# Halves of x2 transposed by DMA instead of TensorE, with the logits at the end of TensorE's step and routing and scatters one step later

### Which function is being tuned?

```python
x = layernorm(x + attn(x))                 # sigmoid(x @ gate_w.T + b) * exclusive decay scan of (x @ B_w.T @ C_w.T)
x = layernorm(x + xattn(x, ctx))           # softmax(Sim) attention, feats @ W_qv + b_qv; this x is "x2" in the kernel
logits = x @ router_w.T + experts_bias
rw, sel = top_k(logits, 2); rw = softmax(rw)
moe = sum over the 2 chosen e of rw_e * (silu(x @ w1_e) * (x @ w3_e)) @ w2_e
shared = (silu(x @ sw1) * (x @ sw3)) @ sw2
return layernorm(x + moe + shared)
```

### What does the change do?

The eight f16 transposes of a pair move from TensorE to eight DMA transposes SBUF to SBUF, issued by SyncE; ScalarE's copy and the PSUM bank of the transposes go. The logits stand at the end of TensorE's step, in bank 1. Routing on DVE and the ranks come a step later (d = i - 4), at the start of DVE's step, and the scatters too (i - 6). The pipeline has one more step. The store of x2T is issued one step after its transposes.

```diff
-        x2T_ps = bank(1).bitcast(F16)
-        lg_ps = bank(3)[...]; rank_ps = bank(3)[...]; total_ps = bank(3)[...]
+        lg_ps = bank(1)[...]; rank_ps = bank(1)[...]; total_ps = bank(1)[...]
-        STEPS = range(-1, NP + 3)
+        STEPS = range(-1, NP + 4)
 # SyncE, first in each step
+                if real(d):
+                    sp.wait_ge(xlo_s, d + 1)
+                    wait(sp, lg_mm, d - 1)
+                    wait(sp, x2T_out[d % 2], 16 * turn(d, 2))
+                    row = xrow[d % 4][:, :, 0:D].bitcast(F16)
+                    for s in range(2):
+                        for k in range(2 * DC):
+                            sp.dma_start(x2T[d % 2][:, (k * 2 + s) * P:(k * 2 + s + 1) * P], row[:, s, k * P:(k + 1) * P], transpose=True) \
+                                .then_inc(x2T_in[d % 2], 16)
+                if real(e):
+                    sp.wait_ge(x2T_in[e % 2], 128 * turn(e, 2) + 128)
+                    sp.dma_start(x2Td[e], x2T[e % 2]).then_inc(x2T_out[e % 2], 16)
...
-                if real(d):
-                    sp.wait_ge(x2T_s, d + 1)
-                    sp.dma_start(x2Td[d], x2T[d % 2]).then_inc(x2T_out[d % 2], 16)
 # GpSimd
-            for i in range(-1, NP + 5):
-                a, c, e = i, i - 2, i - 5
+            for i in range(-1, NP + 6):
+                a, c, e = i, i - 2, i - 6
 # ScalarE
-                if real(d):
-                    act.wait_ge(x2T_mm, d + 1)
-                    wait(act, x2T_out[d % 2], 16 * turn(d, 2))
-                    wait(act, lg_mm, d - 1)
-                    s_.copy(x2T[d % 2], x2T_ps).then_inc(x2T_s, 1)
 # DVE: the routing block (L781 to L809), unchanged inside, moves from behind the first
 # statistics to the start of the step, as route(d)
-                a, b, c, d = i, i - 1, i - 2, i - 3
+                a, b, c, d = i, i - 1, i - 2, i - 4
+                if real(d):
+                    route(d)
 # TensorE
                 if real(a):
                     pe.wait_ge(xT_in[a % 2], 16 * turn(a, 2) + 16)
-                    wait(pe, lg_s, i - 3)
-                    wait(pe, place_s, (i - 3) // 2)
-                    wait(pe, count_s, (i - 3) // 2)
...
-                if real(d):
-                    pe.wait_ge(xlo_s, d + 1)
-                    wait(pe, x2T_s, d)
-                    row = xrow[d % 4][:, :, 0:D].bitcast(F16)
-                    for s in range(2):
-                        for k in range(2 * DC):
-                            last = tr(x2T_ps[:, (k * 2 + s) * P:(k * 2 + s + 1) * P], row[:, s, k * P:(k + 1) * P], ident_h[:, :])
-                    last.then_inc(x2T_mm, 1)
...
-                if real(d):            # after cum
-                    pe.wait_ge(x2T_s, d + 1)
-                    ... logits ...
+                if real(e) and e % 2:  # after cum; e = i - 4
+                    ... ranks and totals, moved here from behind pc ...
...
-                if real(d) and d % 2:  # after pc
-                    ... ranks and totals ...
+                if real(d):            # after pc
+                    pe.wait_ge(x2T_in[d % 2], 128 * turn(d, 2) + 128)
+                    pe.wait_ge(rw_s, 2)
+                    wait(pe, lg_s, d)
+                    wait(pe, place_s, d // 2)
+                    wait(pe, count_s, d // 2)
+                    ... logits ...
```

More of the change, by code:

```diff
@@ L91, in build @@
         x1T_ps = bank(0)
-        x2T_ps = bank(1).bitcast(F16)
         gate_ps = bank(2).rearrange("p (s n) -> p s n", s=2)
         bp_ps = bank(3).rearrange("p (s n) -> p s n", s=2)
-        lg_ps = bank(3)[:, 0:2 * E].rearrange("p (s e) -> p s e", s=2)
-        rank_ps = bank(3)[:, 32:32 + 4 * E].rearrange("p (s e) -> p s e", s=4)
-        total_ps = bank(3)[:, 96:96 + E]
+        lg_ps = bank(1)[:, 0:2 * E].rearrange("p (s e) -> p s e", s=2)
+        rank_ps = bank(1)[:, 32:32 + 4 * E].rearrange("p (s e) -> p s e", s=4)
+        total_ps = bank(1)[:, 96:96 + E]
         cum_ps, hqT_ps = bank(4), bank(4)
@@ L247, in build @@
         x2_out = [sem(f"x2_out{i}") for i in range(2)]
+        x2T_in = [sem(f"x2T_in{i}") for i in range(2)]
         x2T_out = [sem(f"x2T_out{i}") for i in range(2)]
@@ L261, in build @@
         wsc_s, whi_s, wlo_s = sems("wsc_s whi_s wlo_s")
[L263 to L266, removed]
+        bp_mm, gate_mm, sim_mm, cum_mm, lg_mm, aT_mm, rank_mm, qv_mm, hq_mm, pc_mm, x1T_mm, hc_mm = sems(
+            "bp_mm gate_mm sim_mm cum_mm lg_mm aT_mm rank_mm qv_mm hq_mm pc_mm x1T_mm hc_mm")
+        th_s, aexp_s, aT_s, verow_s, x1_s, hqT_s, x1T_s, x2_s, xhi_s, qT_s = sems(
+            "th_s aexp_s aT_s verow_s x1_s hqT_s x1T_s x2_s xhi_s qT_s")
         bpw_s, nsmax_s, vcol_s, gated_s, rinv_s, anorm_s, bn1_s, mv1_s, lg_s, m8_s, i8_s, idx_s, oh_s, ohb_s, xmeta_s = sems(
@@ L372, in _ @@
             for i in STEPS:
-                b, c, d = i - 1, i - 2, i - 3
+                c, d, e = i - 2, i - 3, i - 4
+                if real(d):
[10 more added lines that the diff above has]
+                    sp.dma_start(x2Td[e], x2T[e % 2]).then_inc(x2T_out[e % 2], 16)
                 if real(i) and real(i + 2):
@@ L430, in _ @@
             sp.wait_ge(wlo_s, UNITS)
-            sp.wait_ge(x2T_s, NP)
             for i in range(2):
@@ L556, in _ @@
             for i in STEPS:
-                a, b, c, d = i, i - 1, i - 2, i - 3
+                a, b, c = i, i - 1, i - 2
                 if i >= 0:
@@ L750, in stats, with route @@
                 last.then_inc(mv_s, 1)
+            def route(d):
+                dve.wait_ge(lg_mm, d + 1)
+                wait(dve, i8_s, d)
+                v.scalar_tensor_tensor(out=lg[:, :, :], in0=lg_ps, scalar=1 / WSCALE,
+                                       in1=ebias_sb[:, :].unsqueeze(1).to_broadcast([P, 2, E]),
+                                       op0=ALU.mult, op1=ALU.add).then_inc(lg_s, 1)
+                dve.wait_ge(lg_s, d + 1)
+                for s in range(2):
+                    last = v.max(top2[:, 2 * d + s, :], lg[:, s, :])
+                last.then_inc(m8_s, 1)
+                dve.wait_ge(m8_s, d + 1)
+                for s in range(2):
+                    last = v.max_index(i8[:, d % 2 * 2 + s, :], top2[:, 2 * d + s, :], lg[:, s, :])
+                last.then_inc(i8_s, 1)
+                if d % 2:
+                    h = d // 2
+                    dve.wait_ge(i8_s, d + 1)
+                    v.tensor_copy(idxf[:, :, :], i8[:, :, 0:TOPK]).then_inc(idx_s, 1)
+                    dve.wait_ge(idx_s, h + 1)
+                    v.tensor_tensor(oh[:, :, :, :].rearrange("p s k e -> p (s k) e"),
+                                    iota8[:, :].unsqueeze(1).to_broadcast([P, 4 * TOPK, E]),
+                                    idxf[:, :, :].rearrange("p s k -> p (s k)").unsqueeze(2).to_broadcast([P, 4 * TOPK, E]),
+                                    ALU.is_equal).then_inc(oh_s, 1)
+                    for k in (2 * h % 4, 2 * h % 4 + 1):
+                        wait(dve, row_out[k], 64 * (h // 2))
+                    v.tensor_copy(xrow4[h % 2][:, :, D + 1], idxf[:, :, 0])
+                    v.tensor_scalar(xrow4[h % 2][:, :, D].bitcast(U32), place0[:, :], float(4 * L * TOPK * h), None, ALU.add) \
+                        .then_inc(xmeta_s, 1)
+                    dve.wait_ge(oh_s, h + 1)
+                    v.tensor_tensor(ohb[:, :, :], oh[:, :, 0, :], oh[:, :, 1, :], ALU.add).then_inc(ohb_s, 1)
             for i in STEPS:
-                a, b, c, d = i, i - 1, i - 2, i - 3
+                a, b, c, d = i, i - 1, i - 2, i - 4
+                if real(d):
+                    route(d)
                 if real(a):
@@ L780, in _ @@
                     stats(two(x1pre), bn1, bn1_s, mv1, mv1_s, a)
-                if real(d):
[L782 to L786, removed]
-                    for s in range(2):
[L788 to L793, removed]
-                if real(d) and d % 2:
[L795 to L809, removed]
                 if real(b):
@@ L995, in _ @@
             for i in STEPS:
-                a, b, c, d = i, i - 1, i - 2, i - 3
+                a, b, c, d, e = i, i - 1, i - 2, i - 3, i - 4
                 def bias(dst, which):
@@ L1052, in _ @@
                     mm(cum_ps, tri[:, :], bpw, start=True, stop=True).then_inc(cum_mm, 1)
-                if real(d):
-                    pe.wait_ge(x2T_s, d + 1)
[L1055 to L1063, removed]
+                if real(e) and e % 2:
+                    h = e // 2
+                    pe.wait_ge(ohb_s, h + 1)
+                    wait(pe, place_s, h)
+                    wait(pe, count_s, h)
+                    mm(rank_ps, tri_b[:, :], ohb[:, :, :], start=True, stop=False)
+                    for k in range(3):
+                        mm(rank_ps[:, k + 1:4, :], ones_b[:, :], ohb[:, k:k + 1, :].to_broadcast([P, 3 - k, E]),
+                           start=False, stop=k == 2)
+                    for k in range(4):
```

(11 more changed lines are left out.)

### What does the profiler show before the change?

One profiled execution on the slowest core, in us unless ns is written; L12 is line 12 of the kernel. 1 busy time (PEld: TensorE's weight loads), 2 busy tenths in 40 slices (PEclk: granted clock), 3 DMA queues, 4 the chain that ended last, 5 costly groups with the idle time before them and its releaser, 6 DMA issues.

```text
span 1510.3 us, 34539 instructions
## 1 busy us (share of the span) xinstructions
PE 1408.6 (93%) x11590; PEld 1211.9 (80%) x11591; DVE 868.5 (58%) x1970; ACT 688.9 (46%) x1136; POOL 612.0 (41%) x883
## 2 busy tenths in 40 slices
PE   2799999999999997789999999999999997999995
PEld 1587777777777886578888888888888886888885
DVE  3467677776777664544444444444444444776667
ACT  0466655566555543234444444444444442444443
POOL 0346666666666554302222222222222223444444
PEclk9799999999999998899999999999999999999998
DMA  7344454455544421411212121212121223555553
GB/s 201 91 135 149 149 165 150 148 156 146 165 151 131 127 95 61 134 49 58 69 56 70 56 69 56 69 57 68 56 69 57 68 84 133 169 168 164 165 175 119
DMA packets 119374, 168.35 MB, mean 111 GB/s; under 512 B 13932, under 2 KB 79090, under 8 KB 119282
## 3 DMA queue, kind: packets, MB, share of 16 engines
q1 hardware_dynamic: 97522, 122.97, 28.2%
q0 software_dynamic: 13056, 35.80, 6.1%
q10 hardware_dynamic: 8704, 8.39, 1.6%
HBM read 101.93 MB, written 65.18 MB: 111 GB/s over the span
## 4 chain that ended last, share of the span: by engine, by line
PE 58%; POOL 22%; issue 14%; DMA 2%; DVE 2%; SPq 1%; ACT 1%; POOLq 0%; DVEq 0%
PE ps L1125 35%; PE ps L1189 13%; POOL expert_rows L497 8%; PE ps L1143 5%; POOL wall L487 3%; POOL nrm L469 3%; POOL area L514 2%; POOL area L506 2%; PE ps L1176 2%; POOL nrm L473 1%; POOL nrm L466 1%; POOL nrm L471 1%; PE ps L1018 1%; DMA area<-in_wunits 1%; PE ps L1024 0%
## 5 line engine op out<-in xcount | busy, mean ns | idle before, releaser
L1125 PE MATMUL ps<-area,wall 128*128 128x256 f16 x4992 | 578.1, 274 | 12.6 <-DVE area L887 7.0
L1125 PEld LDWEIGHTS ps<-area,wall 128*128 (+1 forms) x4992 | 486.4, 98 | 71.4 <-issue 11.6
L1189 PE MATMUL ps<-wall,area 128*128 x1728 | 200.5, 273 | 3.3 <-DVE area L929 1.1
L932 DVE SCALAR_TENSOR_TENSOR area<-area,ps 128x1024 f32<-128x1024 f32 x72 | 87.9, 1221 | 200.2 <-ACT area L659 200.1
L1189 PEld LDWEIGHTS ps<-wall,area 128*128 128x128 f16 x1728 | 167.5, 98 | 27.4 <-issue 8.2
L524 POOL TENSOR_TENSOR dest<-second,area 128x2 uint32<-128x2 uint32 x72 | 13.9, 193 | 402.4 <-ACT area L655 366.0
L529 POOL DMA_INDIRECT expert_out<-area,dest x144 | 139.9, 972 | 82.9 <-POOL dest L524 52.2
L651 ACT CAST area<-area 128x1024 f16<-128x1024 f32 x72 | 75.2, 1045 | 174.7 <-DVE area L926 174.7
L497 POOL DMA_INDIRECT expert_rows<-area,posr x128 | 126.1, 985 | 36.7 <-issue 35.7
L659 ACT ACTIVATE area<-ps 128x1024 f32<-128x1024 f32 x72 | 73.7, 1024 | 141.9 <-PE ps L1125 141.9
L929 DVE TENSOR_TENSOR area<-area 128x1024 f16<-128x1024 f32 x72 | 88.2, 1225 | 81.2 <-ACT area L651 81.2
(11 more groups left out here) (161 smaller groups left out, 2265.2 us busy)
## 6 DMA issues: line engine op xcount, KB each, us to landing
area<-expert_rows SPq DMA_DIRECT2D x72, 258.0 KB, 2.8
area<-expert_out SPq DMA_DIRECT2D x64, 256.0 KB, 4.1
area<-in_wunits SPq DMA_DIRECT2D x54, 256.0 KB, 2.9
area<-in_xT SPq DMA_DIRECT2D x32, 256.0 KB, 3.0
area<-in_x SPq DMA_DIRECT2D x32, 256.0 KB, 2.8
area<-in_cT SPq DMA_DIRECT2D x32, 256.0 KB, 3.4
area<-in_ctxt SPq DMA_DIRECT2D x32, 256.0 KB, 3.0
x_rows<-area SPq DMA_DIRECT2D x32, 256.0 KB, 2.1
```

The costliest lines, as they stand in the source:

```text
L932: v.scalar_tensor_tensor(out=tthg, in0=tthg, scalar=1.0, in1=g_ps, op0=ALU.add, op1=ALU.mult).then_inc(thg_s, 1)
L1125: last = mm(acc_ps[:, hch * TR:(hch + 1) * TR], wunit(e, w * DC + ch, pw, hch * P, (hch + 1) * P), xT[:, at:at + TR], start=ch == 0 and k ...
L1189: last = mm(ty_ps[:, h, :], thT[c.slot(2)][:, pa, at:at + P], wdown(ec, hch, pw), start=hch == 0 and k == 0, stop=hch == HC - 1 and k == 2)
```

### How fast was the old version?

| | |
|---|---|
| median of 3 runs | 1513.52 us |
| profiled execution, its own time | 1512.1 us |
| its span | 1510.3 us |
| PE, PEld busy | 1408.6 us (93%), 1211.9 us (80%) |
| DVE, ACT, POOL busy | 868.5, 688.9, 612.0 us |
| 60 to 560 us: PE busy | 136.8 of 140, 192.9 of 200, 156.8 of 160 us |
| 560 to 620 us: PE busy | 41.9 of 60 us |
| chain that ended last, by engine | PE 58%, POOL 22%, issue 14%, DMA 2% |
| same chain, the largest lines | L1125 35%, L1189 13%, L497 (scatters) 8% |

### What happened to the run time?

Change in run time: +1.6%.

| | before | after |
|---|---|---|
| median | 1513.39 us (4 runs) | 1536.82 us (4 runs, 1533.06 to 1544.11) |
| ratio, 95% interval | | 1.0163 (1.012 to 1.0206) |
| profiled execution, its span | 1512.1 us, 1510.3 us | 1544.11 us, 1542.3 us |
| PE, DVE, ACT, POOL busy | 1408.6, 868.5, 688.9, 612.0 us | 1430.2, 828.8, 658.2, 615.7 us |
| one middle step (mean of 28) | 17.06 us | 17.69 us |

The change made the kernel slower by 1.6%, with an interval from 1.2 to 2.1%. The profiled execution is the slowest of the four. Its span is 32.0 us longer, and five marks in TensorE's program say where.

What follows compares the result with a forecast made beforehand. Two loops, TensorE's and GpSimd's, were taken to set the 17.05 us middle step almost together. Savings of 20 and 8 us against 5 us of drain gave 1513.5 - 28 + 5 = 1490, predicted as 1491 us, range 1474 to 1550.

Steps and rivals of the forecast that it cites:

- GpSimd's wait for the statistics of x2: GpSimd's loop, steps with scatters and weight cuts: its 1.08 us wait mostly vanishes, 0.9 us over about 22 middle steps, 20 us.
- where the prediction took 0.9: Saving per step: 0.9 us over about 22 middle steps, and about 0.9 us in some 9 steps elsewhere.
- where it took 28: Total step saving before the drain: 20 us from middle steps plus 8 us from steps without scatters and at the end.
- The 0.40 us that the prediction also took out: TensorE's step: the wait for ScalarE's copy, 0.40 us, goes along with eight transposes of 0.61 us.
- They have about 12 us between the low halves and the logits' new place, so anything up to 1.2 us each is hidden: Eight DMA transposes before the logits: no row prices one, but up to 1.2 us each is hidden.
- The rival that was priced: SyncE's queue: some 2 us per transpose, 19.5 us steps, about 1585 us; chance given only for slower overall, 0.30.
- The drain, forecast at 5 us net: After the last pairs: places follow eight DMA transposes, one more pair of scatters; 5 us after the earlier qv's return.

### Why was the prediction wrong?

The forecast was 1491 us with a range from 1474 to 1550, and faster with a chance of 0.62; measured were 1536.8 us, 1.6% slower. The time lies in the range, on the other side.

**The main cause.** The change put the logits near the end of TensorE's step, and TensorE now stands there in about every other step, for one of two reasons: the last of the eight DMA transposes is late (up to 1.3 us), or DVE has not yet counted the ranks made in this same step (0.77 us). Behind these waits the granted clock falls to its lower level for a while, and that costs more than the waits: over the 28 middle steps 14.5 us of waits and 32.6 us of slower matmuls, worked out from each step's idle time and mean clock. Either wait is enough to keep the kernel slower. With the wait for the count alone taken away (ranks in another PSUM bank) it took 1531.7 us; with the wait for the low halves' transposes alone taken away (logits from the high half only) 1525.8 us; with both taken away 1490.9 us, 1.5% faster than before (ratio 0.9854, 0.9838 to 0.9871), although SyncE still issued all eight transposes.

**That the work taken from TensorE and ScalarE lets the multiplies slip ahead of GpSimd, and GpSimd's wait for the statistics of x2 goes: right as a mechanism.** DVE's pair of multiplies went from 3.10 to 0.48 us in one middle step (one multiply from 0.79 to 0.29 us in the median). Without the two waits the mean middle step is 16.01 us against 17.06, which is 1.05 us less where the prediction took 0.9, and over 28 steps 29.6 us where it took 28. Of these, 16.1 us are work that TensorE no longer does and 13.5 us are its waits for the multiplies. The 0.40 us that the prediction also took out, the wait for ScalarE's copy, had stood before a weight load, and the matmuls had not waited there: worth nothing. It is the DMA transposes that bring the gain, and not the new order: with the new order, TensorE's own transposes and no wait at the logits the multiplies still took 3.11 us, the step 17.27 us and the kernel 1525.9 us. That the kernel without waits met the forecast of 1491 us is in part luck, since its drain cost 7.6 us where 5 were forecast.

**"They have about 12 us between the low halves and the logits' new place, so anything up to 1.2 us each is hidden": the step that failed first.** The 12 us were read off a step of 17.05 us (12.5 by the trace), and the same prediction shortened that step by about 1 us; the logits also stand ahead of x1's transposes now and hold up the next low halves. In the kernel with no wait at the logits the gap is 10.8 to 11.1 us. Eight transposes hold SyncE's queue for 10.0 to 11.7 us (median of one: 1.23 us), and the last lands 1.15 us after that, so they need 11.2 us at least and 12.9 at most. They can never be hidden in the step that the change was to give. Nor does a late one find slack in the next step: the next pair's transposes start when GpSimd has written its low halves, and these stand behind ScalarE's x2 and copy of x1, TensorE's transposes of x1, and so the logits. In one round of the kernel after, transposes and landing took 12.3 us, logits to low halves 3.6 and the low halves 1.2, together 17.15 us. With the fastest transposes a round takes 16.3 us, the length that several steps have when only the wait for DMA is left. The rival that was priced, 2 us each and a queue that can't keep up, did not happen: in the kernel after SyncE began within 0.03 us of the low halves in every step.

**The wait for the count was not seen at all.** It stands in the diff: ranks and totals move ahead of the logits in the same step, and the logits keep `wait(pe, count_s, d // 2)`. In the kernel before that wait named work of the step before and is not among TensorE's waits in the trace; after, DVE counts only behind its copy of the 2x2 product, and TensorE stands 0.77 us. The Trainium skill, page "PSUM — Partial Sum Buffer", section "PSUM bank collisions raise a hardware error", says that two engines must not touch one bank in the same partitions at once, even at other addresses; that is why the wait can't simply be left out, and why moving the ranks to another bank removes it. No run here had such a collision.

**The clock was put at nothing.** The sum had no term for it, and it became the largest. In the kernel before it was 1.00 from 80 to 560 us, with 13.5 us of waits for the multiplies in that stretch; after it was 0.94, with 14.6 us of waits at the logits. So the waits did not grow, they moved, and eight matmuls that else take 1.97 us took up to 3.76 behind them. What a wait and a low clock cost can be told apart in the kernel in which only the wait for the count is left: a step with neither takes 15.91 us, the step with a wait of 0.77 us (and 0.23 us of ranks) 16.91, and the next one, with no wait and a mean clock of 0.90, 17.69 us. GpSimd's idle time before the low halves rose as well, from 1.78 to 2.93 us in one middle step; that matters only through the round of the transposes. Two matmuls put into the wait brought the loss to the clock from 32.6 to 15.3 us, but cost some 13 us themselves, and the kernel stayed at 1540.1 us. Why the clock falls behind some waits and not behind others stays open: with TensorE's own transposes it stayed up behind 8 of 13 such waits at the same place.

**The drain, forecast at 5 us net, cost 7.7 us.** It is the eight transposes that do it: 67.7 us from the last pair's first product to the shared expert with them, 67.6 us with both waits taken away, about 60 us before and with TensorE's transposes (59.5 and 60.5 us), although those runs had the extra step too. After it the kernel lost 6.1 us more in the profiled execution (3.6 in the first shared pairs, 2.5 in the rest); the kernel without the waits lost nothing there in sum. That part wasn't tried by itself.

### What carries over to other kernels?

When work leaves an in-order engine for a DMA, compare the transfer's whole time, landing included, with the gap in the shortened step, and ask what stands in the queue behind the consumer: if the next transfer's source does, a late transfer is paid in full, step after step. When a block is moved, read every wait that it keeps and ask in which step its producer now runs; one that named old work may now name work of the same step. A wait of TensorE can cost more than its length: look at the granted clock of the step behind it. If two small tiles share a PSUM bank only for space, put them apart before reordering their users.

### What was not expected of the hardware?

- A DMA transpose of 128x128 f16 from SBUF to SBUF held SyncE's queue for 1.10 to 2.42 us, median 1.23, against 0.38 to 0.58 us for an ordinary issue of 256 KB in the same steps.
- Waits of much the same length did or did not take the clock down. Waits of 0.71 to 1.06 us for the multiplies, between f32 products, left it at 1.00 in the run with TensorE's own transposes and no wait for the count. Waits of 0.77 to 0.81 us between the 2x2 product and the 128x8 logits were followed by a low clock 11 of 13 times in the kernel with DMA transposes and logits of the high half, but only 5 of 13 times at the same place in the kernel with TensorE's transposes.
- DVE's multiplies on two 128x128 f32 tiles in SBUF take 0.48 us with no tensor operation of GpSimd beside them, and 3.11 us when two such operations (1.17 and 1.27 us) start during them.
